# A cross-attention and mixture-of-experts kernel: another order of TensorE's attention slot, and an experts' stage with three parts, gates carried in the rows and grouped gathers

## The chip, the core and the metric

The kernel runs on one core of one Trainium2 chip. The metric is the device time of one execution in microseconds (us). TensorE is written PE, VectorE DVE, ScalarE ACT, GpSimd POOL and the DMA queue of SyncE SP, as the profile names them.

## What is computed

There are 64 batches of 128 rows and 128 columns. Each goes through cross-attention with 16 heads of 64 against its own 77 context rows, and then through a layer with eight routed experts, two for each row, and one shared expert.

```python
def attention(query, context, w_q, w_kv, w_out, b_out):      # 64 batches
    q = query @ w_q; k, v = jnp.split(context @ w_kv, 2, axis=-1)
    ...
    attn = jax.nn.softmax(jnp.einsum('bhqd,bhkd->bhqk', q, k) * 64 ** -0.5, axis=-1)
    return jnp.einsum('bhqk,bhkd->bhqd', attn, v)... @ w_out + b_out

def ffn(x2):                                                  # 8192 rows
    logits = x2 @ router_w.T
    _, idx = jax.lax.top_k(softmax(logits), 2)                # gate = the logit itself
    for e in range(8):
        h = silu(x2 @ w1[e].T) * (x2 @ w3[e].T)               # 128 -> 176
        moe_out = moe_out + gate[:, e:e + 1] * (h @ w2[e].T)
    return moe_out + (silu(x2 @ sw1.T) * (x2 @ sw3.T)) @ sw2.T

x = x + attention(layernorm(x), context, ...)
x = x + ffn(layernorm(x))
```

## The kernel before

The program is written by hand, engine by engine, with semaphores; the order on each engine is the order of the code.

**Attention** is a loop over slots t, one batch each. In slot t PE makes, in this order: the scores of batch t (`scores`, three matmul groups on `G` and `xTm`), the values (`values`), piece 0 of `G` for four batches ahead (`g_piece`, three matmuls each, one head for four batches at once), the product of the turned probabilities and the values for batch t-1 (`pv`), and the turns of `P` in four groups of four heads (`p_turn(0)` to `p_turn(3)`), between which lie the other three pieces of `G`, the projection `project(t)` (24 matmuls on `OT_hi` and `OT_lo`, line 1106 and on) and the turn of x and of the normed rows (`turn(t)`, line 1122 and on). The two PSUM banks `Q0` and `Q1` take the turns of `P` in the order 0, 1, 1, 0 and the turn of x in the bank of group 0, so `p_turn(2)` needs the bank of `p_turn(1)` back, which is free when DVE has made `pt_low(1)`, and `turn` needs the bank of group 0 back, which is free after `pt_low(0)`.

For each group ACT copies the high half of the turned `P` out of PSUM (`pt_high`), and DVE makes the low half (`pt_low`). DVE's slot is: maxima and differences of the scores (`piece_max`, `piece_sub`), `v_low`, the sums and the normed `O`, `pt_low(0)`, `pt_low(1)`, the residual of the projection (`residual`, line 809), the moments for both layer norms, a piece of the choice of experts (`choose`), `pt_low(2)`, `pt_low(3)`.

`O` of a batch is split by ACT (`O_hi`) and POOL (`O_lo`, line 511), and SP turns both halves with two transposing DMAs (`turn_heads`) into `OT_hi` and `OT_lo`, which `project` of the next slot but one waits for. POOL's slot also holds the two normed rows (`xln`, `x2f`), two indirect DMAs that scatter each row to its two experts' regions of `xs` (`scatter`, line 431), and in every eighth slot the places of eight batches in these regions (`members`, `place`); the turn of that slot takes `mh`, which `members` writes.

**The experts' stage** is a loop over iterations n of 512 rows each. The batches are taken in two parts, of 40 and 24 (`PART`). With the granules of 256 rows that each expert rounds up to, the parts have 24 and 16 iterations; 16 iterations of the shared expert follow, 56 in all. DVE makes the tables that say which rows belong to which expert (`tables`), all at the end of one slot for each part. In an iteration PE turns the loaded rows (`rows_turn`, eight transposes, copied out by DVE in `turned`, line 1016), makes the three up products (`up_C`, `up_A`, `up_B`) and, two iterations later (`LAG`), the down product. ACT applies silu (line 692 is the first of each iteration), DVE multiplies (`hidden_C`, `hidden_A`) and makes the low half of `hC` (`low_C`, line 1036), and POOL that of `hA` (`low`, line 532). `up_C` has one bank, which is free again after `hidden_C`. Results go to `ys` in DRAM. Rows are fetched back by indirect DMAs on POOL (`gather`, line 538), four an iteration and later six, between POOL's low halves, and DVE adds each, times its gate, to `X` (`mix`, line 1059).

## Time and profile before

| | |
|---|---|
| median of 3 runs | 1155.77 us (1154.19 to 1160.27) |
| the profiled execution, device time | 1151.32 us |
| its span, first to last instruction | 1149.5 us |
| PE busy, share of the span | 954.1 us, 83% |
| DVE busy | 898.5 us, 78% |
| ACT busy | 689.6 us, 60% |
| POOL busy | 758.9 us, 66% |
| granted PE clock, mean | 0.921 of full speed |

The profile is of one execution. Busy times are of an engine's own instructions; an instruction that only waits or issues a DMA does not count on SP. A share over the whole span is a mean over two stages that work differently, so the two are read apart.

### The profile page before, as it was taken

The numbers are of one execution on the slowest core, as the hardware profiler recorded it, in microseconds if no ns is written. First come the engines' busy times: TensorE is split into PE (matmuls) and PEld (weight loads), VectorE is DVE, ScalarE is ACT, GpSimd is POOL, SyncE is SP. The second block draws the span as 40 slices with busy tenths as digits, with TensorE's granted clock in tenths as the row PEclk, the third lists the DMA queues.
The fourth block names the chain that finished last, engine by engine and source line by source line (L and its number), as shares of the span: only waits on it lengthen the run. The fifth ranks groups of instructions, "written<-read, shape, count | busy, mean of one in ns | idle before, by whom it ended". The sixth has DMA issues, their size and how long they took to land.

```text
span 1149.5 us, 29498 instructions
## 1 busy us (share of the span) xinstructions
PE 954.1 (83%) x10016; PEld 775.2 (67%) x10016; DVE 898.5 (78%) x2026; ACT 689.6 (60%) x1454; POOL 758.9 (66%) x1052
## 2 busy tenths in 40 slices
PE   5867899999999998999995999885858876777564
PEld 5555778888787877887884887664747765544332
DVE  3676689998988988898998897883666766788576
ACT  3545677777776766777774676662647764453222
POOL 2232557658778767787776587777765257778785
PEclk9878899999999999999998999996889998888776
DMA  8052224533534433333333343642444444452242
GB/s 262 6 151 31 47 48 86 123 51 70 73 61 71 71 61 63 68 75 64 69 74 70 70 75 57 111 99 50 126 135 139 130 121 122 112 149 80 65 152 76
DMA packets 209713, 102.40 MB, mean 89 GB/s; under 512 B 143489, under 2 KB 201505, under 8 KB 208577
## 3 DMA queue, kind: packets, MB, share of 16 engines
q1 hardware_dynamic: 201376, 83.72, 33.4%
q0 software_dynamic: 8192, 16.79, 5.1%
q8 instruction: 86, 1.41, 0.5%
q14 instruction: 59, 0.48, 0.1%
HBM read 39.65 MB, written 31.46 MB: 62 GB/s over the span
## 4 chain that ended last, share of the span: by engine, by line
PE 44%; issue 14%; POOL 13%; DVE 11%; DMA 9%; another core or an unknown queue 4%; ACT 3%; SPq 1%; DVEq 0%; POOLq 0%; ACTq 0%
DMA OT_lo<-O_lo 8%; PE Q L1219 5%; PE S L1153 5%; PE W L1093 4%; POOL O_lo L511 4%; PE W L1094 3%; PE W L1095 3%; PE W L1106 3%; PE W L1108 3%; PE W L1107 3%; PE S L1206 2%; POOL Yr L538 2%; POOL xs L431 2%; DVE top L920 2%
## 5 line engine op out<-in xcount | busy, mean ns | idle before, releaser
L961 DVE TENSOR_TENSOR pt_lo<-Q,pt_hi 77x512 f16<-77x512 f32 x256 | 164.4, 680 | 39.8 <-ACT pt_hi L622 38.4
L511 POOL TENSOR_TENSOR O_lo<-O,O_hi 128x512 f16<-128x512 f32 x128 | 146.7, 1166 | 31.9 <-ACT O_hi L630 17.7
L622 ACT ACTIVATE pt_hi<-Q 77x512 f16<-77x512 f32 x256 | 144.4, 590 | 26.7 <-PE Q L1219 25.9
L431 POOL DMA_INDIRECT xs<-x2cat,pos x128 | 133.6, 1044 | 31.1 <-issue 31.1
L1219 PE MATMUL Q<-ident,P 128*77 128x128 f32 x1024 | 150.4, 280 | 1.8 <-ACT P L605 1.1
L538 POOL DMA_INDIRECT Yr<-ys,pos_y x128 | 126.8, 991 | 37.4 <-issue 32.6
L1153 PE MATMUL S<-G,xTm 128*128 128x462 f32 (+1 forms) x384 | 145.0, 513 | 0.6 <-ACT G L612 0.6
L1206 PE MATMUL S<-v_hi,pt_hi 96*128 96x65 f16 x1024 | 110.2, 200 | 31.1 <-DVE P L930 28.7
L1219 PEld LDWEIGHTS Q<-ident,P 128*77 128x77 f32 x1024 | 124.2, 151 | 3.4 <-issue 1.8
L1206 PEld LDWEIGHTS S<-v_hi,pt_hi 96*128 96x128 f16 x1024 | 96.9, 99 | 41.4 <-DVE P L930 33.8
L1106 PE MATMUL W<-wo_hi,OT_hi 128*128 128x128 f16 x512 | 93.1, 224 | 34.3 <-DMA OT_lo<-O_lo 34.0
L448 POOL TENSOR_TENSOR x2cat<-x2f,x2cat 128x128 f16<-128x128 f32 x64 | 27.6, 431 | 138.2 <-ACT x2cat L587 138.1
L579 ACT ACTIVATE xTm<-Q 128x264 f32<-128x264 f32 (+5 forms) x71 | 26.7, 375 | 152.4 <-PE Q L1130 108.0
L599 ACT ACTIVATE v_hi<-W 77x512 f16<-77x512 f32 x128 | 75.8, 594 | 61.6 <-PE W L1095 56.0
L605 ACT ACTIVATE P<-P 128x462 f32<-128x462 f32 (+1 forms) x192 | 97.5, 536 | 22.7 <-DVE P L930 22.4
L1207 PE MATMUL S<-v_lo,pt_hi 96*128 96x65 f16 x1024 | 109.6, 197 | 0.0
L1208 PE MATMUL S<-v_hi,pt_lo 96*128 96x65 f16 x1024 | 109.3, 197 | 0.0
L612 ACT ACTIVATE G<-W 128x308 f32<-128x308 f32 x252 | 105.1, 418 | 4.1 <-PE W L1095 3.5
L532 POOL TENSOR_TENSOR hA_lo<-hA,hA_hi 128x512 f16<-128x512 f32 x56 | 65.8, 1176 | 60.8 <-ACT hA_hi L706 59.6
L920 DVE TENSOR_REDUCE top<-S 128x6 f32<-128x462 f32 (+1 forms) x192 | 104.8, 572 | 0.9 <-PE S L1153 0.9
L930 DVE TENSOR_TENSOR P<-S,top 128x462 f32<-128x462 f32 (+1 forms) x192 | 104.7, 572 | 0.0
L1153 PEld LDWEIGHTS S<-G,xTm 128*128 128x128 f32 x384 | 68.6, 192 | 52.7 <-issue 52.7
(211 smaller groups left out, 3297.1 us busy)
## 6 DMA issues: line engine op xcount, KB each, us to landing
xg<-xs SPq DMA_DIRECT2D x80, 128.0 KB
ys<-ysb SPq DMA_DIRECT2D x40, 256.0 KB
xp<-x2cat SPq DMA_DIRECT2D x64, 64.0 KB, 1.5
xg<-xp SPq DMA_DIRECT2D x16, 256.0 KB
y_out<-X SPq DMA_DIRECT2D x16, 256.0 KB
X<-x_in SPq DMA_DIRECT2D x1, 2304.0 KB, 10.1
xs<-x2cat,pos POOLq DMA_INDIRECT x128
xs<-zero_in SPq DMA_DIRECT2D x16, 128.0 KB, 2.5
```

Of the source, the lines that this page charges most:

```text
L431: pool.indirect_dma_start(out=xs_d[0 if b < PART[0] else 1][:, :], out_offset=index(pos, b, k), in_=x2cat[:, b % RING, :], in_offset=None) ...
L511: pool.tensor_tensor(O_lo[:, half_], O[:, (t + 1) % 2, half_], O_hi[:, half_], ALU.subtract).then_inc(s["p_Olo"], 1)
L538: pool.indirect_dma_start(out=Yr[:, b % YR, k, :], out_offset=None, in_=ys_d[p][:, :], in_offset=index(pos_y, b, k)).then_inc(s[f"ga{b % Y ...
L622: act.activation(pt_hi[0:NK, j % 2, c * 512:(c + 1) * 512], QB[q_bank(j, c)][0:NK, :], ACT.Copy).then_inc(s["a_PThi"], 1)
L920: dve.tensor_reduce(top[:, j % 2, lo:hi], SB[p][:, 0:(hi - lo) * NK].rearrange("p (h k) -> p h k", k=NK), AX.X, ALU.max).then_inc(s["d_max ...
L961: dve.tensor_tensor(pt_lo[0:NK, j % 2, c * 512:(c + 1) * 512], QB[q_bank(j, c)][0:NK, :], pt_hi[0:NK, j % 2, c * 512:(c + 1) * 512], ALU.s ...
L1106: pe.matmul(WB[2][:, 0:D], OT_hi[:, c, :], wo_hi[:, c, :], start=(c == 0), stop=False)
L1153: pe.matmul(SB[p][:, 0:(hi - lo) * NK], xTm[:, j % 2, 0:NQ], G_flat[:, ds((half_ * GB + j) * HK + lo * NK, (hi - lo) * NK)], start=True, s ...
L1206: pe.matmul(out, ph, v_hi[:, b, h, :], start=True, stop=False)
L1207: pe.matmul(out, ph, v_lo[:, b, h, :], start=False, stop=False)
L1208: last = pe.matmul(out, pl, v_hi[:, b, h, :], start=False, stop=True)
L1219: last = pe.transpose(QB[q_bank(j, c)][0:NK, i * NQ:(i + 1) * NQ], P[:, j % 2, h * NK:(h + 1) * NK], ident[:, :])
```

## The change

In the attention slot three engines' code is put in another order:

- PE: `p_turn(1)`, pieces 2 and 3 of `G`, `turn`, `p_turn(2)`, `project`, `p_turn(3)`. Before it was `p_turn(1)`, piece 2, `project`, `turn`, piece 3, `p_turn(2)`, `p_turn(3)`.
- ACT takes piece 3 of `G` ahead of the copy of the turned x.
- DVE's residual moves from behind `pt_low(1)` to the head of the next slot.

For the experts:

- There are three parts, of 24, 24 and 16 batches, with 16, 16 and 12 iterations; with the 16 shared ones, 60 in all. `tables` is made in six pieces, one at the end of each of six slots; the scaling of the gates moves from `tables` to `choose`.
- A row in `xs` is 264 numbers of two bytes and no longer 256: the gate travels with it. POOL copies the gate into the row ahead of each scatter (`set_gate`, two copies of one column a slot), and the second scatter of a batch goes one slot later than the first. The result is multiplied by the gate where it leaves PSUM: by ACT in four pieces, or by DVE for odd iterations of the first part.
- The shared expert's rows are loaded by a transposing DMA, without PE's turns and DVE's copies. The ring of loaded rows has six places for four, and a load waits for the result of six iterations back, where it waited for the turn of four back.
- POOL makes the low half of `hA` in the first 16 iterations only, and DVE afterwards. After its slots POOL does nothing but 128 gathers, four batches to a group, and DVE adds a group with two wide additions at iterations that `add_at` gives (one group in 2.75 iterations).
- The down product uses two banks in turn from iteration 9 on, and PE reads the next iteration's table entries ahead of the down product.

```diff
-PART = [40, 24]
+PART = [24, 24, 16]
+XC = 264
...
# PE, slot(t)
                 if gon:
                     g_piece(2)
+                if gon:
+                    g_piece(3)
+                if any(turns(t)):
+                    turn(t)
+                if now:
+                    p_turn(2)
                 if on(t, 2, LAST):
                     project(t)
-                if any(turns(t)):
-                    turn(t)
-                if gon:
-                    g_piece(3)
                 if now:
-                    p_turn(2); p_turn(3)
+                    p_turn(3)
...
# DVE, slot(t)
+                if on(t, 3, NB + 3):
+                    residual(t - 1)
                 if on(t, 0, NB):
                     piece_max(0); piece_max(1); piece_sub(0); piece_max(2); piece_sub(1); piece_sub(2)
...
-                if on(t, 2, LAST):
-                    residual(t)
...
-                if t in TAB_SLOT:
-                    tables(TAB_SLOT.index(t))
+                for p in range(NP):
+                    if on(t - TAB_SLOT[p], 0, TAB_PIECES):
+                        tables(p, t - TAB_SLOT[p])
...
# DVE, experts
+            def low_A(n):
+                wait(dve, "g_hA", n + 1)
+                wait(dve, "f_y", n - HR + 1)
+                dve.tensor_tensor(hA_lo[:, n % HR, :], hA[:, n % 2, :], hA_hi[:, n % HR, :], ALU.subtract).then_inc(s["e_loA"], 1)
...
+            def add_gathered(q):
+                gathered(dve, q)
+                if add_at[q] >= shared_at(q):
+                    wait(dve, "e_X", ORDER.index(q) + 1)
+                for k in range(2):
+                    wait(dve, "e_add", 2 * q + k)
+                    dve.tensor_tensor(X4(q), X4(q), Yr[:, q % YR, k, :], ALU.add).then_inc(s["e_add"], 1)
...
# POOL
+            def scatters(t):
+                one, two = t - S_SCATTER, t - S_SCATTER - 1
+                if on(two, 0, NB):
+                    set_gate(two, 1)
+                if on(one, 0, NB):
+                    set_gate(one, 0)
+                if on(two, 0, NB):
+                    pool.wait_ge(s["p_gate"], 2 * two + 2 + (two + 1 < NB))
+                    scatter(two, 1)
+                if on(one, 0, NB):
+                    pool.wait_ge(s["p_gate"], 2 * one + 1)
+                    scatter(one, 0)
...
+            for q in range(NS):
...
+                if q >= YR:
+                    pool.wait_ge(s["e_add"], 2 * (q - YR + 1))
                 for k in range(2):
...
+                    for i in range(GB):
+                        gather(q, k, i)
...
# SP, load_rows(n), shared expert
-                sp.dma_start(xg[:, n % XG, :, :], xp_d[k * NT:(k + 1) * NT, :].rearrange("(i p) n -> p i n", p=128)).then_inc(ring, 16)
+                sp.dma_start(turned_in(n), xp_d[k * NT:(k + 1) * NT, :], transpose=True).then_inc(ring, 16)
```

On PE, the end of an attention slot stands like this before, from the last matmul of the projection to the scores of the next slot (W, Q and S are PSUM banks; `xln` and `x2f` are the rows that `turn` turns).

```order
L1108 MATMUL W<-wo_hi,OT_lo 128x128
L1122 MATMUL Q<-ident,xln 128x128
L1125 MATMUL Q<-ident,x2f 128x128
L1130 MATMUL Q<-rw,xTm 128x8
L1093 MATMUL W<-cg_hi,a_hi 128x308
L1094 MATMUL W<-cg_lo,a_hi 128x308
L1095 MATMUL W<-cg_hi,a_lo 128x308
L1219 MATMUL Q<-ident,P 77x128 x8
L1153 MATMUL S<-G,xTm 128x462 x2
```

And so in the change, from piece 3 of `G` to the first matmuls of the projection, and from its last one to the scores.

```order
L1191 MATMUL W<-cg_hi,a_hi 128x308
L1192 MATMUL W<-cg_lo,a_hi 128x308
L1193 MATMUL W<-cg_hi,a_lo 128x308
L1220 MATMUL Q<-ident,xln 128x128
L1223 MATMUL Q<-ident,x2f 128x128
L1226 MATMUL Q<-rw,xTm 128x8
L1315 MATMUL Q<-ident,P 77x128 x4
L1204 MATMUL W<-wo_hi,OT_hi 128x128
...
L1206 MATMUL W<-wo_hi,OT_lo 128x128
L1315 MATMUL Q<-ident,P 77x128 x4
L1249 MATMUL S<-G,xTm 128x462 x2
```

The eight turns of `P` that stood together behind the projection are now four on either side of it, and `turn` with `p_turn(2)` stands ahead of it.

On DVE, a slot with a piece of the tables reads so in the change, from `pt_low(1)` to the first maxima of the next slot.

```order
L1048 TENSOR_TENSOR pt_lo<-Q,pt_hi 77x512 x2
L900 BN_STATS bn<-X 128x6
L903 BN_STATS bn<-X 128x6
L909 BN_AGGR mv<-bn 128x2
L911 BN_AGGR mv<-bn 128x2
L1048 TENSOR_TENSOR pt_lo<-Q,pt_hi 77x512 x2
L980 TENSOR_TENSOR ctx_raw<-ctx_raw 1x256
L981 TENSOR_REDUCE ctx_raw<-ctx_raw 1x32
L982 TENSOR_TENSOR ctx_raw<-kc,ctx_raw 1x32
L983 TENSOR_SCALAR ctx_raw<-ctx_raw 1x32
L891 SCALAR_TENSOR_TENSOR X<-W,so,xb 128x128
L1007 TENSOR_REDUCE top<-S 128x6 x2
```

The table's piece (lines 980 to 983, in `ctx_raw`) and the residual (line 891) now stand between `pt_low(3)` and the next maxima.

In the experts' stage DVE has these rows for one iteration before, with the additions of gathered rows.

```order
L1016 COPY xT<-Q 128x1024
L1036 SCALAR_TENSOR_TENSOR hC_s<-hC,fs,hC_s 48x512
L1023 TENSOR_TENSOR hC<-W,siluC 48x512
L1030 SCALAR_TENSOR_TENSOR hA<-S,fs,siluA 128x512
L1059 SCALAR_TENSOR_TENSOR X<-Yr,best,X 128x128 x4
```

And these in the change, for a routed iteration of the second part without an addition.

```order
L1104 COPY xT<-Q 128x1024
L1125 SCALAR_TENSOR_TENSOR hC_s<-hC,fs,hC_s 48x512
L1131 TENSOR_TENSOR hA_lo<-hA,hA_hi 128x512
L1111 TENSOR_TENSOR hC<-W,siluC 48x512
L1119 SCALAR_TENSOR_TENSOR hA<-S,fs,siluA 128x512
```

The low half of `hA` (line 1131) came to DVE from POOL, and the additions went from every iteration to one group in 2.75.

## Rows read from the trace of the kernel before

**Rows 1.** Busy time by stretch (stretch, length, engines' busy time, PE clock, DMA share, GB/s).

```profile
149.00:759.60 610.60, 572.67 (x6442) 476.65 (x6441) 534.93 (x1370) 430.86 (x996) 450.59 (x698) 0.99 0.39 74
759.60:794.20 34.60, 19.72 (x222) 16.11 (x221) 18.55 (x44) 13.34 (x25) 24.23 (x36) 0.69 0.31 66
794.20:884.80 90.60, 67.51 (x746) 57.66 (x745) 57.55 (x101) 50.76 (x85) 62.26 (x74) 0.89 0.42 122
884.80:934.50 49.70, 44.35 (x554) 39.67 (x553) 38.69 (x49) 38.14 (x60) 13.84 (x12) 1.00 0.45 129
934.50:1131.30 196.80, 132.52 (x1099) 88.05 (x1097) 141.82 (x238) 77.79 (x122) 151.17 (x149) 0.83 0.39 111
```

**Rows 2.** The scores' matmuls (line 1153) in that stretch, six recorded a slot.

```profile
149.00:759.60 610.60, 123.02 (x330) 58.22 (x331) 0.99 0.39 74
```

**Rows 3.** The first silu of an iteration (line 692) by stretch.

```profile
884.80:934.50 49.70, 8.19 (x12) 1.00 0.45 129
934.50:1131.30 196.80, 18.28 (x27) 0.83 0.39 111
```

**Rows 4.** PE's timeline in an undisturbed slot (start, duration, instruction).

```profile
577.91 0.64 PE L1219 MATMUL Q<-ident,P 128*77 128x128 f32 x4
...
579.67 0.23 PE L1106 MATMUL W<-wo_hi,OT_hi 128*128 128x128 f16 x1
...
581.03 0.28 PE L1122 MATMUL Q<-ident,xln 128*128 128x128 f32 x1
...
581.91 1.04 PE L1219 MATMUL Q<-ident,P 128*77 128x128 f32 x8
582.78 2.24 PE L1153 MATMUL S<-G,xTm 128*128 128x462 f32 x6
```

**Rows 5.** DVE's timeline in the same slot (in brackets: idle time, and what ended it).

```profile
574.21 1.17 DVE L920 TENSOR_REDUCE top<-S 128x6 f32<-128x462 f32 x2
...
579.92 1.27 DVE L961 TENSOR_TENSOR pt_lo<-Q,pt_hi 77x512 f16<-77x512 f32 x2
581.65 0.35 DVE L809 SCALAR_TENSOR_TENSOR X<-W,so,xb 128x128 f32<-128x128 f32 x1 [0.45 <-PE W L1108]
...
584.93 1.17 DVE L920 TENSOR_REDUCE top<-S 128x6 f32<-128x462 f32 x2
```

**Rows 6.** ACT's timeline in the same slot.

```profile
578.59 0.59 ACT L622 ACTIVATE pt_hi<-Q 77x512 f16<-77x512 f32 x1 [0.19 <-PE Q L1219]
```

**Rows 7.** Who waited for whom, 149 to 760 us (total, times, longest).

```profile
PE W L1106 <- DMA OT_lo<-O_lo: 25.6, 23, 2.4
```

**Rows 8.** POOL's timeline, a slot with places and the undisturbed slot.

```profile
339.22 0.33 POOL L406 TENSOR_TENSOR mh<-pk 128x64 f16<-128x64 f32 x1
...
573.99 2.29 POOL L511 TENSOR_TENSOR O_lo<-O,O_hi 128x512 f16<-128x512 f32 x2 [0.30 <-ACT O_hi L630]
...
580.18 0.96 POOL L431 DMA_INDIRECT xs<-x2cat,pos  x1 [0.30 <-issue]
```

**Rows 9.** DVE's timeline, first and last instruction of the second part's tables (23 in all).

```profile
840.88 0.45 DVE L875 TENSOR_TENSOR ctx_raw<-base,kc 128x8 f32<-128x8 f32 x1
...
849.19 0.24 DVE L912 TENSOR_SCALAR best<-best,fs 128x48 f32<-128x48 f32 x1
```

**Rows 10.** DVE's costliest groups, 884 to 934 us (busy, mean ns; idle before).

```profile
L1036 DVE SCALAR_TENSOR_TENSOR hC_s<-hC,fs,hC_s 48x512 f16<-48x512 f32 x13 | 13.9, 1072 | 0.4
L1016 DVE COPY xT<-Q 128x1024 f16<-128x1024 f16 x13 | 9.0, 692 | 8.4 <-PE Q L1259 8.4
```

**Rows 11.** DVE's costliest groups, 941 to 985 us.

```profile
L1036 DVE SCALAR_TENSOR_TENSOR hC_s<-hC,fs,hC_s 48x512 f16<-48x512 f32 x6 | 4.5, 745 | 0.2
...
L1030 DVE SCALAR_TENSOR_TENSOR hA<-W,fs,siluA 128x512 f32<-128x512 f32 x3 | 2.3, 751 | 0.1
```

**Rows 12.** POOL's groups, 941 to 985 us.

```profile
L538 POOL DMA_INDIRECT Yr<-ys,pos_y x25 | 24.2, 968 | 6.6 <-issue 6.1 <-DVE X L1059 0.2
L532 POOL TENSOR_TENSOR hA_lo<-hA,hA_hi 128x512 f16<-128x512 f32 x6 | 6.9, 1158 | 6.8 <-ACT hA_hi L706 6.7
```

More of the change, by code:

```diff
@@ L723, in _ @@
                     gate_A(n)
+                if n > 0 and LAST + n <= TAIL:
+                    slot(LAST + n)
         @block.vector
@@ L865, in choose, with tables @@
                     first_of_ties(1).then_inc(s["d_pick"], 1)
-            def tables(p):
+                    dve.tensor_scalar(best[:, c, :], best[:, c, :], fs[:, 15:16], None, ALU.mult).then_inc(s["d_gate"], 1)
+            def tables(p, piece):
                 c, g = P_END[p], PGRAN[p]
@@ L1069, in _ @@
+            turned(0)
+            for n in range(max(NI + LAG + 2, n_end)):
+                if n + 1 < NR:
                     turned(n + 1)
-                if n == 0:
-                    residual(LAST)
                 if on(n - 1, 0, NI):
                     low_C(n - 1)
+                if on(n - 1, LOW_POOL, NI):
+                    low_A(n - 1)
+                if on(n - LAG - 1, 0, NR) and not y_on_act(n - LAG - 1):
+                    result_out(n - LAG - 1)
+                if on(n - LAG - 1, NR, NI):
+                    shared_add(n - LAG - 1 - NR)
+                for q in range(NS):
+                    if add_at[q] == n:
+                        add_gathered(q)
@@ L1076, in _ @@
                     hidden_A(n)
-                if on(n - LAG, NR, NI):
-                    shared_add(n - LAG - NR)
-                for b in gathers.get(n - 1, ()):
-                    mix(b, min(max(n - LAG - NR + 1, 0), NS))
+                if n > 0 and LAST + n <= TAIL:
+                    slot(LAST + n)
         @block.tensor
@@ L1250, in rows_turn @@
             def rows_turn(n):
-                pe.wait_ge(s[f"xg{n % XG}"], sum(32 if m < NR else 16 for m in range(n % XG, n + 1, XG)))
+                rows_loaded(pe, n)
                 if n == 0:
```

384 lines of the change are left out of this document (216 added, 168 removed).

## The prediction

> **What bounds the kernel now.** I read the stages apart first [rows 1]. From the scores of batch 8 to those of batch 63 the span holds 610.6 us, and PE is busy for 572.7 of them at 0.99 of its clock: 94%. The 330 recorded matmuls of the scores are six a slot, so this is 55 slots [rows 2] of 11.10 us. The reader is to see that PE sets the pace there, and that little more than half a us a slot is idle. The timeline of one slot without a stall shows what an undisturbed one takes: DVE's last maxima start at 574.21 and the next at 584.93, and PE's next scores at 582.78, with no idle time noted in PE's rows; DVE, on the other hand, waits 0.45 us for the projection [rows 4, 5]. So PE leads and DVE has a little slack. Of what lies on PE, the longest wait is named in the waits: 25.6 us in 23 slots for the turned `O_lo` [rows 7].
>
> The experts' stage is another kernel. In 884.8 to 934.5 twelve iterations take 49.7 us, 4.14 each, with PE busy for 89% [rows 1, 3]. From 934.5, where the gathers start, 27 iterations take 196.8 us, 7.29 each, and PE is busy for 67% [rows 1, 3]. POOL is busy for 151 of the 197: it makes the low half of `hA`, on which the down product waits, and the gathers between. 27 iterations at the earlier pace would take 112 us, so some 85 us lie there. That is the largest thing in the profile that a change could take.
>
> **Attention: a new loop.** The order on PE takes the projection out of the way of `turn` and gives `OT_lo` about 1.3 us more (`turn` and piece 3, 581.03 to 581.91, and half of the eight turns behind them [rows 4]). But `p_turn(2)` needs its bank back, and that is free after `pt_low(1)`. In the slot shown `pt_low(1)` ends at 579.92 + 1.27 = 581.19 and `p_turn(2)` starts at 581.91 [rows 4, 5]: the bank is free 0.7 us before PE comes. In the new order PE comes without the projection ahead of it, 1.36 us earlier (579.67 to 581.03) [rows 4], and waits. What then follows is a loop. From the end of `pt_low(1)`: a handover to PE, 0.05 (ACT's copy starts 0.04 after the turn's end, 577.91 + 0.64 against 578.59) [rows 4, 6]; `p_turn(2)`, half of the 0.87 between 581.91 and 582.78, 0.44; the projection 1.36; from the start of `p_turn(3)` to ACT's copy 0.68 (577.91 to 578.59); the copy and a handover 0.59 + 0.04; `pt_low(3)` 0.64; the residual, which now stands there, 0.35, of which the next overlaps some 0.08 (584.93 is where the next starts, and DVE's rows run into each other); then DVE from its first maxima to the end of `pt_low(1)`, 581.19 - 574.21 = 6.98, without a wait in it [rows 4 to 6]. The sum is 11.05 us. PE's own work is 572.7 / 55 = 10.4 [rows 1], so the loop decides: 55 x 11.05 = 608 us. The 25.6 us of waits for `OT_lo` go, and come back as about 0.65 us a slot in front of `turn` and `p_turn(2)`. Bounds: 10.6 a slot if part of the chain overlaps, 11.3 if every handover costs another 0.05.
>
> DVE's tables lie in that loop too, behind `pt_low(3)`. The second part's tables took 849.43 - 840.88 = 8.55 us with stalls in them [rows 9]; I take 7.5 for each of the two tables that fall into these slots, bounds 7 and 8.6: 15 us. The old one, at the end of one slot, goes with the 610.6.
>
> POOL's `mh` is the other wait. `O_lo` starts about 3.7 us after `pt_low(1)` (2.53 to ACT's copy of group 3 by the terms above, then two copies of 0.59 each), and from its start to the end of the second scatter are 581.14 - 573.99 = 7.15 us [rows 8]. Two gate copies are new. No row shows them; the smallest POOL row here is 0.33 and nothing is the least, so 0 to 0.7, and I take 0.5. `members` 0.33 follows [rows 8]. That is 11.7 us after `pt_low(1)`, 0.65 after the next one, where `turn` in a slot with places wants it; with some 0.4 us of matmuls on `mh` behind it, `p_turn(2)` is 1.1 us late in six slots: 7 us. Together 608 + 15 + 7 = 630, 19 us more than now. The stretch 759.6 to 794.2 I leave at its 34.6: the copy of x on ACT no longer waits for the projection, and POOL has more to do.
>
> **Experts.** First 16 iterations: 90.6 us now [rows 1], of which DVE's 8.55 us of tables and what waits behind them go. POOL now needs 1.16 + 0.15 for the low half, 0.96 + 0.30 for each of two scatters and 0.5 for the gates, 4.35 us [rows 8, 12], more than PE's 4.14. 16 x 4.35 = 70, and 10 for the start with its waits on POOL: 80, bounds 74 and 90.
>
> From iteration 16, POOL's low half is DVE's. An iteration on DVE: the copy of x 0.69, `low_C` 0.75 (1.07 as long as POOL's low half runs beside it, 0.745 where it is gathers), two products of 0.75, the low half at 0.75 by the nearest row with two inputs of that width [rows 10, 11], 3.7; and a group's two additions, 512 columns wide, at the same 0.75, 1.5 in 2.75 iterations, 0.55. That is 4.2, just over PE's 4.14. In shared iterations the copy of x and PE's turns go and an addition of the same length comes. 43 iterations to the start of the last one: 181 us. Bounds: 4.0 and 4.8.
>
> The end: from the last silu 6.5 us of DVE until the additions of group 13, then eight gathers for group 15 at (24.2 + 6.1) / 25 = 1.21 us [rows 12], 10; their landing, additions and the store 6.5: 23 (18.2 now). Over all, 128 gathers at 1.21 are 155 us and have some 190: not the bound. The stage is 80 + 181 + 23 = 284 us, where 1149.5 - 794.2 = 355.3 are now.
>
> **The sum.** 149.0 + 630 + 34.6 + 284 = 1097.6 us of span, where it is 1149.5 (149.0 us ahead of batch 8 unchanged): 52 less. The profiled execution took 1151.3, so 1099; against the median of 1155.77, 0.4% above it, the same ratio of 0.955 gives 1103.
>
> **The rivals.** *The loop does not form*, because PE still comes after `pt_low(1)`: then a slot is about 10.4, 36 us less, 1067. Against it stands that every term has a row. 0.13.
>
> *DVE does not keep 4.2 us.* It is busy for 78% of 884.8 to 934.5 and for 72% behind it [rows 1], and would be at nearly all of its time; every wait on ACT between `hidden_A` and `low_A` adds. At 0.6 us an iteration it is 26 us more, 1129. 0.17.
>
> *The turned load is slow.* The trace has no transposing DMA from DRAM; the nearest is that of `O_lo`, of the same size, which made PE wait 2.4 us at most [rows 7]. At 8 us for each of 16, 3.8 above the iteration, 61 us come back: 1164, no gain. 0.04.
>
> *The other side: gathers held up by DVE.* All 128 stand in one row on POOL from about iteration 19, at some 906 us. If each has to wait for a DVE instruction of 0.75 with two inputs in SBUF, its pitch is 2.0 and they end at 1162, with the end behind them 1169. At a pitch of 1.85 it is the time of now: that decides. Rows speak against it: in the stretch of gathers `low_C`, with two such inputs, keeps 745 ns and the gather 968 ns [rows 11, 12]; only beside POOL's own low half does `low_C` take 1072 [rows 10]. 0.04. The Trainium skill, page "SBUF — State Buffer", section "Who interferes with whom", says that a VectorE instruction with two SBUF inputs contends with a GpSimd instruction that reads SBUF, and that the second to issue is blocked until the first has finished. The trace agrees for the low half, with 1072 against 745 ns, and shows no such thing for the gathers; by the rule the low half's move to DVE is a gain, and were the gathers such readers, this rival would hold.
>
> **How the numbers follow.** The forecast's own case, 1080 to 1122, has 0.55, and 0.07 is left for what I do not see. The range goes past the first two rivals, from 1065 to 1135. A measurement of this kernel tells about 0.5% from no change. Faster are the forecast's case, the first two rivals and 0.05 of what is left: 0.90. The last two rivals end at about 1160 and above; with the other 0.02 they are 0.04 for the same and 0.06 for slower.
>
> **What would show it.** Right: scores 11.0 us apart; PE idle in front of `turn` or `p_turn(2)`, ended by DVE's `pt_lo`; no wait for `OT_lo`; the slot after the old tables gone; iterations of 4.2 us throughout, no growth where the gathers start; DVE over 90% there. Wrong: slots of 10.3; iterations over 4.8; gathers more than 1.85 us apart; PE waiting for loaded rows.

## The result

The changed kernel takes 1248.86 us (median of 10 runs, 1246.44 to 1256.59) where the kernel before takes 1153.65 on the same chip: a ratio of 1.083, 95% interval 1.080 to 1.086. It is 8.3% slower, where 4.5% faster was predicted, and the time lies outside the range of 1065 to 1135. The profiled execution took 1249.5 us, with a span of 1247.7.

The windows of the changed kernel, cut at the scores of batch 8, the scores of batch 63, the first silu of iterations 0, 16 and 59, and the end (columns as in [rows 1], the engines in the order PE, its weight loads, DVE, ACT, POOL; [rows 1] has one cut more, at iteration 28).

```profile
146.30:800.50 654.20, 602.52 (x6442) 496.86 (x6441) 552.62 (x1390) 441.70 (x994) 462.78 (x787) 0.96 0.36 69
800.50:838.10 37.60, 22.16 (x223) 18.73 (x222) 22.29 (x50) 13.71 (x25) 24.54 (x37) 0.66 0.36 73
838.10:935.40 97.30, 70.78 (x749) 59.98 (x748) 64.72 (x106) 49.66 (x98) 61.62 (x101) 0.88 0.37 103
935.40:1224.40 289.00, 195.68 (x1707) 141.88 (x1705) 169.60 (x240) 141.18 (x289) 121.34 (x126) 0.81 0.43 108
1224.40:1247.70 23.30, 5.57 (x63) 4.60 (x61) 9.95 (x15) 2.72 (x4) 11.28 (x12) 0.60 0.35 114
```

Term by term (the rows of the attention are split with the slots' starts, read from the scores):

| Term | predicted | measured |
|---|---|---|
| ahead of batch 8 | 149.0 | 146.3 |
| 55 slots, the loop alone | 608 | 55 x 11.08 = 609.4 |
| slots with places | 7 | 5 x 0.91 = 4.6 |
| DVE's tables in the attention | 15 | the rest of 654.2: 40.2 |
| to the first silu | 34.6 | 37.6 |
| iterations 0 to 15 | 80 | 97.3 |
| iterations 16 to 58 | 181 | 289.0 |
| the end | 23 | 23.3 |
| span | 1097.6 | 1247.7 |

So the loop and the end came as forecast, and the places at 0.9 us a slot where 1.1 was put. The span is 150 us longer than forecast: 108 of them lie in the 43 iterations from 16 on, 25 in the tables, 17 in the first 16 iterations.

**The loop** is there. PE's timeline in slot 43, which has no stall but the loop's, and DVE's two low halves ahead of it. In brackets stand idle time and what ended it: "issue" where the profile shows nothing that the engine waited for, "remote" where it shows a signal but not its sender.

```profile
566.99 1.27 DVE L1048 TENSOR_TENSOR pt_lo<-Q,pt_hi 77x512 f16<-77x512 f32 x2
```

```profile
567.73 0.33 PE L1220 MATMUL Q<-ident,xln 128*128 128x128 f32 x1 [0.40 <-DVE pt_lo L1048]
...
568.41 0.63 PE L1315 MATMUL Q<-ident,P 128*77 128x128 f32 x4
568.88 0.22 PE L1204 MATMUL W<-wo_hi,OT_hi 128*128 128x128 f16 x1
...
570.67 1.33 PE L1249 MATMUL S<-G,xTm 128*128 128x462 f32 x3
```

PE waits 0.40 us in front of the turn for DVE's low half of P, and the slots follow each other at 11.08. The wait is for `pt_low(0)`, the first of the two instructions, which is what `turn` needs: `p_turn(2)` then starts when the turn is done, at 568.41, 0.15 us after `pt_low(1)` has ended (568.26). The 25.6 us of waits for the turned `O_lo` [rows 7] are no longer in PE's list for this stretch; in their place stand these two (total, times, longest):

```profile
PE Q L1220 <- DVE pt_lo L1048: 22.0, 46, 2.2
PE S L1302 <- DVE P L1017: 14.4, 14, 2.6
```

**The tables.** The second row above belongs to the slots with pieces of tables and to those right behind them. Here is DVE at the end of one such slot, and PE behind it:

```profile
463.05 0.69 DVE L1048 TENSOR_TENSOR pt_lo<-Q,pt_hi 77x512 f16<-77x512 f32 x1 [1.10 <-ACT pt_hi L701]
463.65 0.21 DVE L974 TENSOR_TENSOR ctx_raw<-ctx_raw,kc 128x64 f32<-128x64 f32 x1
...
464.15 1.02 DVE L977 TENSOR_TENSOR ctx_raw<-ctx_raw,kc 1x256 f32<-1x256 f32 x1
465.21 0.41 DVE L978 TENSOR_REDUCE ctx_raw<-ctx_raw 1x32 f32<-1x256 f32 x1
465.65 0.35 DVE L891 SCALAR_TENSOR_TENSOR X<-W,so,xb 128x128 f32<-128x128 f32 x1
```

```profile
467.69 0.20 PE L1302 MATMUL S<-v_hi,pt_hi 96*128 96x65 f16 x1 [0.94 <-DVE P L1017]
```

The piece takes DVE 2.0 us (463.65 to 465.65), of which PE stands idle for about one; but the slot takes 15.0. Most of the rest is the clock. Six slots without pieces (28 to 33, cut where six slots of 11.08 us end) beside the six with the first table (35 to 40):

```profile
369.00:435.50 66.50, 62.78 (x703) 51.62 (x702) 57.80 (x151) 47.76 (x109) 49.91 (x83) 1.00 0.40 67
447.40:536.50 89.10, 77.27 (x698) 64.17 (x697) 73.35 (x174) 50.44 (x110) 52.58 (x87) 0.85 0.25 52
```

The same 700 matmuls keep PE busy 14.5 us longer, because the granted clock fell to the lower of its two levels (1.2 GHz) for a part of each of these slots (0.77 to 0.89 slot by slot, mean 0.85). That is two thirds of the 22.6 us; idle time is the other third. Before, the whole table cost one slot of 22.74 us (scores at 616.56 and 639.30), 12 more than its neighbours.

DVE's own time for this table has also grown: its 22 instructions take 14.2 us together, where the same ones take 6.1 in tables_slack below. All six pieces start within 0.1 us of POOL's `O_lo`, and several of their instructions that begin beside it take about as long as one of its two halves. So it is in PE's slot 38, where the first two did 32 numbers each:

```profile
493.35 2.28 POOL L584 TENSOR_TENSOR O_lo<-O,O_hi 128x512 f16<-128x512 f32 x2 [1.34 <-ACT O_hi L709]
```

```profile
493.39 1.15 DVE L985 TENSOR_SCALAR tab<-ctx_raw 1x32 int32<-1x32 f32 x1
494.57 1.10 DVE L986 SCALAR_TENSOR_TENSOR tab<-ctx_raw 1x32 int32<-1x32 f32 x1
```

**The experts' stage.** Hardly any of the 108 us shows up as a wait of PE that the program asks for: PE's waits for a named engine or load come to 36.7 us in these 43 iterations, and to 38.2 in a kernel without gathers (no_gathers, below), which takes 92.5 us less. PE's idle stretches that end with "issue" come to 56 us here, and to none there. Iteration 25, POOL (the first and last of eight gathers), PE, SP and DVE in turn:

```profile
997.56 0.95 POOL L609 DMA_INDIRECT w_raw<-ys,pos_y  x1 [19.82 <-DVE X L1157]
998.82 0.96 POOL L609 DMA_INDIRECT w_raw<-ys,pos_y  x1 [0.30 <-issue]
...
1006.39 0.96 POOL L609 DMA_INDIRECT w_raw<-ys,pos_y  x1 [0.30 <-issue]
```

```profile
1003.36 0.27 PE L1191 MATMUL W<-xT,wC_hi 128*128 128x256 f16 x1 [0.18 <-issue]
1004.79 0.27 PE L1192 MATMUL W<-xT,wC_hi 128*128 128x256 f16 x1 [1.17 <-issue]
1005.50 0.27 PE L1193 MATMUL W<-xT,wC_lo 128*128 128x256 f16 x1 [0.45 <-issue]
1006.24 0.27 PE L1191 MATMUL W<-xT,wC_hi 128*128 128x256 f16 x1 [0.47 <-issue]
1008.35 0.37 PE L1192 MATMUL W<-xT,wC_hi 128*128 128x256 f16 x1 [1.84 <-issue]
1009.09 0.38 PE L1193 MATMUL W<-xT,wC_lo 128*128 128x256 f16 x1 [0.37 <-issue]
1009.26 0.42 PE L1191 MATMUL S<-xT,w1A_hi 128*128 128x256 f16 x1
```

```profile
1000.52 0.37 SPq L386 DMA_DIRECT2D ys<-ysb  x1
1004.76 1.43 SPq L374 DMA_DIRECT2D xg_late<-xs  x2
1010.46 0.37 SPq L386 DMA_DIRECT2D ys<-ysb  x1
```

```profile
1006.23 0.75 DVE L1119 SCALAR_TENSOR_TENSOR hA<-W,fs,siluA 128x512 f32<-128x512 f32 x1 [4.39 <-remote]
```

No matmul here has a wait between it and the one before, yet all but the last come 0.7 to 2.1 us apart where they came 0.11 apart in the iteration before. SP's pair of load issues takes 1.43 us instead of 0.93. DVE's product starts 4.4 us after DVE is free (its last instruction ends at 1001.83), and its inputs were there by then (the up product's last matmul at 1000.12, the silu from 1000.94 to 1001.62). It begins some four gathers into the run and ends 1.7 us after the end of the last, when PE's matmuls follow each other again without gaps (0.21 apart, at the lower clock). This recurs with the other groups of eight, which start some 20 us apart. Within a group the gathers keep a pitch of 1.26 us.

The kernel before shows the same, where mostly four gathers stood between two of POOL's low halves; these rows of POOL (the last of eight gathers between 968 and 979, one low half among them), ACT and PE I had not read:

```profile
978.15 0.94 POOL L538 DMA_INDIRECT Yr<-ys,pos_y  x1 [0.30 <-issue]
```

```profile
980.19 0.68 ACT L692 ACTIVATE siluC<-W,fs 48x512 f32<-48x512 f32 x1 [5.26 <-remote]
```

```profile
974.18 0.27 PE L1094 MATMUL S<-xT,w3A_hi 128*128 128x256 f16 x1 [1.09 <-issue]
```

The first 16 iterations are 17 us over. These are PE's waits in them for rows of x from POOL, for POOL's `mh` and for loaded rows; that for `mh` is in iteration 7, and nearly all of the rest falls in the first three iterations (they take 25.6 us, 12.5 above three of the forecast's 4.35).

```profile
PE Q L1233 <- POOL mh L456: 6.9, 1, 6.9
PE Q L1223 <- POOL x2f L514: 4.7, 2, 4.2
PE Q L1356 <- DMA xg_late<-xs: 3.1, 1, 3.1
...
PE Q L1356 <- DMA xg_early<-xs: 2.1, 2, 1.8
```

### The profile page after: what moved, and what is told of

Its sections match the earlier page's. It is cut to its first block, busy times and chain, and to the rows that moved or that the text cites. A ratio compares the mean times of both kernels' runs of the same rounds, so it can differ in the third digit from the quotient of the medians.

```text
span 1247.7 us, 30302 instructions
## 1 busy us (share of the span) xinstructions
PE 1003.6 (80%) x10072; PEld 808.0 (65%) x10072; DVE 913.8 (73%) x2010; ACT 725.2 (58%) x1574; POOL 731.0 (59%) x1141
## 3 DMA queue, kind: packets, MB, share of 16 engines
q8 instruction: 87, 1.43, 0.5%
## 4 chain that ended last, share of the span: by engine, by line
PE 33%; DVE 29%; issue 16%; POOL 7%; ACT 5%; DMA 3%; another core or an unknown queue 3%; DVEq 2%; SPq 1%; POOLq 0%; ACTq 0%
PE S L1249 7%; PE Q L1315 6%; DVE P L1017 6%; DVE top L1007 5%; DVE v_lo L1024 4%; DVE pt_lo L1048 3%; DVE O L1041 3%; PE W L1204 2%; PE W L1205 2%; PE W L1206 2%; POOL w_raw L609 2%; DVEq L224 2%; PE W L1193 1%; PE Q L1220 1%
## 5 line engine op out<-in xcount | busy, mean ns | idle before, releaser
L1048 DVE TENSOR_TENSOR pt_lo<-Q,pt_hi 77x512 f16<-77x512 f32 x256 | 170.2, 682 | 115.2 <-ACT pt_hi L701 114.3
L701 ACT ACTIVATE pt_hi<-Q 77x512 f16<-77x512 f32 x256 | 151.4, 593 | 128.3 <-PE Q L1315 127.0
L609 POOL DMA_INDIRECT w_raw<-ys,pos_y x128 | 126.1, 985 | 170.3 <-DVE X L1157 121.9
L1315 PE MATMUL Q<-ident,P 128*77 128x128 f32 x1024 | 170.3, 293 | 9.1 <-DVE pt_lo L1048 2.9
L691 ACT ACTIVATE G<-W 128x308 f32<-128x308 f32 x252 | 102.2, 420 | 4.0 <-PE W L1193 3.9
L1304 PEld LDWEIGHTS S<-v_hi,pt_lo 96*128 96x128 f16 x1024 | 100.6, 101 | 0.0
L1303 PEld LDWEIGHTS S<-v_lo,pt_hi 96*128 96x128 f16 x1024 | 100.3, 103 | 0.0
L1191 PE MATMUL W<-cg_hi,a_hi 96*128 96x308 f32 x252 | 92.0, 365 | 9.7 <-issue 9.6
## 6 DMA issues: line engine op xcount, KB each, us to landing
xs<-zero_in SPq DMA_DIRECT2D x3, 1056.0 KB, 10.9
```

Source lines behind the costliest of these rows:

```text
L609: pool.indirect_dma_start(out=Yr[:, q % YR, k, i * D:(i + 1) * D], out_offset=None, in_=ys_d[batch_part(b)][:, :], in_offset=index(pos_y, ...
L701: act.activation(pt_hi[0:NK, j % 2, c * 512:(c + 1) * 512], QB[q_bank(j, c)][0:NK, :], ACT.Copy).then_inc(s["a_PThi"], 1)
L1048: dve.tensor_tensor(pt_lo[0:NK, j % 2, c * 512:(c + 1) * 512], QB[q_bank(j, c)][0:NK, :], pt_hi[0:NK, j % 2, c * 512:(c + 1) * 512], ALU.s ...
L1303: pe.matmul(out, ph, v_lo[:, b, h, :], start=False, stop=False)
L1304: last = pe.matmul(out, pl, v_hi[:, b, h, :], start=False, stop=True)
L1315: last = pe.transpose(QB[q_bank(j, c)][0:NK, i * NQ:(i + 1) * NQ], P[:, j % 2, h * NK:(h + 1) * NK], ident[:, :])
```

## The experiments

All start from the changed kernel. The stages are those of the windows above; the ratio is to the kernel before, run beside each; "one" is a single execution. They ran on several chips, on which the kernel before took 1144 to 1159 us, so kernels are compared by the ratio and stages by their profiles.

| Kernel | batches 8 to 63 | it. 16 to 58 | end | time | ratio (95%) |
|---|---|---|---|---|---|
| changed | 654.2 | 289.0 | 23.3 | 1248.86 | 1.083 (1.080 to 1.086) |
| no_gathers | 655.8 | 196.5 | 13.6 | 1144.12 | 0.992 (0.990 to 0.995) |
| three_each | 653.6 | 251.3 | 23.1 | 1212.99 | 1.052 (1.050 to 1.054) |
| two_each | 653.9 | 191.7 | 69.5 | 1197.18 | 1.038 (1.036 to 1.040) |
| old_slot | 645.3 | 288.8 | 22.4 | 1244.12 | 1.079 (1.075 to 1.083) |
| tables_slack | 618.2 | 282.7 | 26.6 | 1205.44 | 1.051 (1.046 to 1.057) |
| tables_whole | 637.6 | 268.2 | 24.7 | 1219.19 | 1.064 (1.058 to 1.069) |
| half_rows | 650.9 | 293.7 | 27.5 | 1255.87 | 1.094 (1.089 to 1.100) |
| slack_two | 617.9 | 192.6 | 69.4 | 1158.75 | 1.011 (1.006 to 1.016) |
| late | 616.7 | 189.7 | 69.1 | 1156.49 | 1.011 (1.008 to 1.013) |
| five_in_two | 618.4 | 194.7 | 44.6 | 1135.30 | 0.993 (0.991 to 0.995) |
| edges | 616.7 | 189.5 | 45.9 | 1133.53 | 0.985 (0.982 to 0.988) |
| edges_three | 618.2 | 199.5 | 36.7 | 1133.19 | 0.983 (0.980 to 0.986) |
| plain | 654.0 | 197.3 | 17.9 | 1153.21 | one (1159.25 before) |
| burst | 689.5 | 288.1 | 23.2 | 1283.94 | one (1159.25 before) |

**no_gathers: is it the gathers?**

```diff
-                if q >= YR:
-                    pool.wait_ge(s["e_add"], 2 * (q - YR + 1))
-                for k in range(2):
-                    for i in range(GB):
-                        gather(q, k, i)
...
             def add_gathered(q):
-                gathered(dve, q)
```

> The changed kernel without its 128 gathers: POOL issues none, DVE adds what lies in the ring without waiting for them (so the routed part of the result is left out of the sum). Theory A, gathers that follow each other at 1.26 us hold up the other engines' instruction queues: PE's idle gaps that nothing in the profile explains (58 us after 955 us in the changed kernel) vanish, DVE's and SP's with them, iterations 16 to 58 take 4.2 to 4.4 us (185 us where the changed kernel took 289), the end shrinks to about 9 us, and the time is 1248.9 - 104 - 14 = 1130 us. Rival B, DVE's own chain or the loads bound these iterations: they stay above 6 us each, and only the end shrinks, 1230 us. Rival C, half and half (the clock's fall without the gaps is half of it): about 1180 us.

Its window of iterations 16 to 58:

```profile
939.30:1135.80 196.50, 158.33 (x1705) 123.68 (x1704) 166.82 (x238) 137.50 (x288) 6.75 (x9) 0.97 0.47 121
```

92.5 us of the 108 go with the gathers, and 9.7 at the end. PE is busy with the same matmuls for 158.3 us instead of 195.7 (clock 0.97 against 0.81), so 37 of the 92.5 are the clock's fall and 55 are idle time. Theory A holds. The time is 14 us over its 1130: the end takes 13.6 where 9 was put, and iteration 16 takes 13.4 because its rows come late, without which the iterations are at 4.4.

**three_each and two_each: the pace.** Both wait on PE's marks ahead of a gather; two_each has `('f_C', 'f_B')[g % 2]`, `g // 2` and `PACE = 4.0`.

```diff
         PACE = 2.75
+        FIRST_G = ROUTED[0] + LAG + 1
...
+                        g = (2 * q + k) * GB + i
+                        wait(pool, ('f_C', 'f_A', 'f_B')[g % 3], min(FIRST_G + g // 3 + 1, NI))
                         gather(q, k, i)
```

> The changed kernel with the same 128 gathers, none taken away, but each one waits for one of PE's three marks of an iteration (end of the up product's C, A and B), so three an iteration, some 1.4 us apart, with no run of eight. Theory A1, only the unbroken run of more than four or five gathers holds up the queues, and a short break after each is enough: iterations of 4.3 us, 43 of them 185 us, end about 23 us, time 1145 us. Theory A2, what counts is the rate of gathers, and 0.7 a us is as bad as 0.8: iterations of 6 to 7 us as now, 1235 to 1250 us. Rival B (DVE or loads bound the iterations): as now, 1240 us.

> As three_each, but two gathers an iteration (behind the marks of C and B, some 2.1 us apart), and DVE's additions planned every fourth iteration instead of every 2.75. Some 44 gathers are left when the iterations end, and then follow each other at 1.26 us: 55 us. Theory A1 and A2 alike: no queue is held up, iterations of 4.3 us, 43 of them 185 us, end 61 us: 1248.9 - 104 + 38 = 1183 us. If iterations here are short and in three_each long, the rate is what counts. Rival B: iterations over 6 us and the longer end, 1280 us.

With two gathers an iteration the 43 iterations take 191.7 us, as without any: a few gathers are free. What two_each gives back is its end, 69.5 us for the gathers left over.

three_each takes 251.3 us, 5.8 an iteration, and this number mixes two things. Its gathers kept PE's marks only at first. In iterations 19 to 23, where they did and DVE had nothing to add, an iteration took 5.0 us on average, against 4.2 in two_each and 4.3 in no_gathers: so three spread ones are too many as well, by some 0.7 us. From 983 us on POOL had to wait for DVE's additions, since there is room for two groups of gathered rows only,

```profile
POOL w_raw L610 <- DVE X L1160: 54.1, 10, 8.0
```

and made up for it in unbroken runs of five to nine gathers (from 1003 us on). There single iterations take 8 to 11 us.

**half_rows and plain: what in a gather?** Both leave out a part of the computation: half_rows half of the gathered rows, plain the choice of rows.

```diff
-                pool.indirect_dma_start(out=Yr[:, q % YR, k, i * D:(i + 1) * D], out_offset=None, in_=ys_d[batch_part(b)][:, :],
-                                        in_offset=index(pos_y, b, k)).then_inc(s[f"ga{q % YR}"], 16)
+                at = index(pos_y, b, k).ap
+                pool.indirect_dma_start(out=Yr[0:64, q % YR, k, i * D:(i + 1) * D], out_offset=None, in_=ys_d[batch_part(b)][:, :],
+                                        in_offset=bass.IndirectOffsetOnAxis(ap=at[0:64, :], axis=0)).then_inc(s[f"ga{q % YR}"], 16)
```

> The changed kernel with gathers of the first 64 rows each (half of the gathered rows is left out of the sum), as many gathers in the same unbroken runs. Theory I, what holds up the queues is a cost of each gather, whatever its rows: PE's unexplained gaps stay, iterations 16 to 58 take above 6 us, time 1225 to 1250 us. Theory R, it goes by the rows (their descriptors): half of them is as two full gathers an iteration, the gaps vanish, iterations of 4.5 us, time 1249 - 95 = about 1155 us.

```diff
-                pool.indirect_dma_start(out=Yr[:, q % YR, k, i * D:(i + 1) * D], out_offset=None, in_=ys_d[batch_part(b)][:, :],
-                                        in_offset=index(pos_y, b, k)).then_inc(s[f"ga{q % YR}"], 16)
+                row = 2 * NQ * (b - sum(PART[:batch_part(b)])) + k * NQ
+                pool.dma_start(Yr[:, q % YR, k, i * D:(i + 1) * D], ys_d[batch_part(b)][row:row + NQ, :]).then_inc(s[f"ga{q % YR}"], 16)
```

> The changed kernel with each of the 128 gathers replaced by a plain transfer of as many bytes (128 rows of 512 bytes, at a fixed place in the same tensor) issued by POOL, so the rows that come are not the routed ones. Theory P, any transfer that POOL makes itself does it: gaps as now, 1235 to 1255 us, if POOL's pitch is as short. Theory X, only the indexed form does it: no gaps, iterations of 4.4 us, 1248.9 - 95 = about 1155 us.

```profile
932.70:1226.40 293.70, 187.59 (x1693) 137.20 (x1694) 165.94 (x237) 140.38 (x289) 118.28 (x128) 0.82 0.36 92
```

```profile
936.20:1133.50 197.30, 158.26 (x1695) 123.78 (x1696) 167.41 (x238) 137.19 (x289) 67.19 (x126) 0.97 0.62 158
```

Half the rows give nothing back (first row): it goes by the gather, not by its bytes or rows. Plain transfers of the same bytes from POOL, issued 0.5 us apart, cost nothing (second row: 197.3, as without gathers). So it is not any transfer that POOL issues. What the two runs do not separate is the indexed form and POOL's own time for it: a gather keeps POOL busy for 0.95 us, a plain transfer for about 0.53, and its run of eight is over in 4.2 us:

```profile
997.89 4.21 POOL L610 DMA_DIRECT2D w_raw<-ys  x8 [9.42 <-DVE X L1157]
```

**burst: does it belong to the experts' stage?**

```diff
+                if t in (20, 22, 29):
+                    first = 10 * (20, 22, 29).index(t)
...
+                        pool.indirect_dma_start(out=extra[:, i % 6, :], out_offset=None, in_=xs_d[0].rearrange("r (a b) -> (r a) b", b=8),
+                                                in_offset=bass.IndirectOffsetOnAxis(ap=where[:, 0:1], axis=0)).then_inc(s[f"gx{i % 6}"], 16)
```

> The changed kernel with three runs of ten further gathers (by a list of equal indices, 16 bytes a row, into a spare tile that nobody reads) on POOL in attention slots 20, 22 and 29, behind its low half of O, where no other gathers go. POOL is some 12 us late there, so PE will wait for POOL's rows in the next slot in any case. Theory G, any unbroken run of gathers does it: from the fifth gather on, PE, DVE, ACT and SP issue instructions about 0.7 us apart with gaps that no wait explains. Rival S, it takes the experts' stage: no such gaps between PE's matmuls while the ten gathers go, only waits for POOL after.

POOL's first and last gather of the second run, and what ACT and DVE did:

```profile
296.78 1.07 POOL L594 DMA_INDIRECT extra<-xs,where  x1 [0.17 <-issue]
...
308.13 0.94 POOL L594 DMA_INDIRECT extra<-xs,where  x1 [0.30 <-issue]
```

```profile
311.25 0.59 ACT L712 ACTIVATE pt_hi<-Q 77x512 f16<-77x512 f32 x1 [12.43 <-remote]
```

```profile
302.61 0.19 DVE L1046 RECIPROCAL rec<-S 128x5 f32<-128x5 f32 x1 [3.65 <-remote]
...
311.19 0.19 DVE L1046 RECIPROCAL rec<-S 128x5 f32<-128x5 f32 x1 [7.94 <-remote]
```

The rows are 16 bytes, no load or store of the experts goes on, and ACT stands until 311.2, some 2 us after the last gather's end at 309.07, and so does DVE but for two instructions at 302.6. PE shows gaps of 0.3 to 0.7 us between matmuls there. Theory G, with one difference: here DVE's and ACT's hold-ups start two gathers in, not five. Each run cost the attention some 12 us (689.5 against 654.2), but that is no price of the hold-up, since POOL's own work behind the ten gathers comes 12 us late as well.

**old_slot: what is the new order worth?** PE's order, ACT's and the residual as before; the core of the edit:

```diff
                 if gon:
                     g_piece(2)
+                if on(t, 2, LAST):
+                    project(t)
+                if any(turns(t)):
+                    turn(t)
                 if gon:
                     g_piece(3)
-                if any(turns(t)):
-                    turn(t)
                 if now:
-                    p_turn(2)
-                if on(t, 2, LAST):
-                    project(t)
-                if now:
-                    p_turn(3)
+                    p_turn(2); p_turn(3)
```

> The changed kernel with the attention slot of before: PE in the order projection, turn, third G piece, the two turns of P; ACT's copy of x ahead of the third G copy; DVE's residual behind the second low half of P. Tables in six pieces, gates in the rows, parts and experts' stage as changed. Theory A, the new order trades the wait for the turned low half of O against a loop through DVE, and is worth little either way: slots without tables 10.8 to 11.1 us, batches 8 to 63 within 15 us of the changed kernel's 654, time 1235 to 1255 us. Rival D, the new order is what makes the attention 44 us longer: batches 8 to 63 take 615 us and the time is about 1208 us.

645.3 us against 654.2: the new order loses 9 us in these profiles and is a small part of the loss. By the time of the whole kernel the difference is not clear of the intervals (1.079 against 1.083). Slots without a stall take 10.2 to 10.9 in the old order and 11.08 in the new, and the old order still waits 21 us for `OT_lo`; the slots behind those with places take 14.0.

**tables_slack and tables_whole: where DVE's tables stand.**

```diff
                 if on(t, 0, NB):
-                    pt_low(2); pt_low(3)
+                    pt_low(2)
+                for p in range(NP):
+                    if on(t - TAB_SLOT[p], 0, TAB_PIECES):
+                        tables(p, t - TAB_SLOT[p])
+                if on(t, 0, NB):
+                    pt_low(3)
...
-                for p in range(NP):
-                    if on(t - TAB_SLOT[p], 0, TAB_PIECES):
-                        tables(p, t - TAB_SLOT[p])
```

> The changed kernel, with each piece of DVE's tables between the last two low halves of P (where DVE waits 1.1 to 1.3 us for ACT's copy in the changed kernel's slots) instead of behind the last one. Theory T, a piece at the slot's end lies whole in the loop that sets the slot, makes PE wait, and the waits cost PE its clock for 3 to 7 us a time: ten slots with pieces take 144 us where ten without take 111 (40 us with those that follow); in the new place most of a piece lies in DVE's wait, slots with pieces take 11.3 to 12.3, and the time is 1249 - 30 = about 1219 us. Rival, the pieces delay the last low half of P just as much, and the next batch's first product with it: 1245 us.

> The changed kernel with the six pieces of a table in one slot, as before the change. Theory T: what costs is not DVE's 7 us of tables but the number of stalls, each with its fall of the clock; one long stall costs what it cost before, 12 us a table in the attention, 24 for two where the pieces cost 40: time about 1233 us, and the third table, in the experts' stage, adds up to 8: 1233 to 1241. Rival, cutting is cheaper: 1249 or above.

The slots of the first table in tables_slack, and the first instruction of its piece that took 1.15 us in the changed kernel:

```profile
446.80:514.30 67.50, 63.78 (x698) 52.26 (x697) 64.00 (x173) 48.21 (x110) 52.94 (x87) 1.00 0.33 68
```

```profile
480.16 0.16 DVE L985 TENSOR_SCALAR tab<-ctx_raw 1x32 int32<-1x32 f32 x1
```

67.5 us for six, where the changed kernel took 89.1, at a full clock: the same instructions, 36 us less over the attention. In one slot each (tables_whole, `TAB_PIECES = 1`) two tables cost 16.6 us less than in pieces. The sizes are near those of theory T on both counts. But the new place does two things at once: the piece lies in DVE's wait for ACT, and it no longer meets POOL's `O_lo`. DVE's time for the first table is 14.2 us in the changed kernel, 8.3 in tables_whole, where only the first instructions run beside `O_lo`, and 6.1 here. What each of the two is worth no run separates. tables_whole also has shorter iterations from 16 on (268.2). Its edges (the ends of the experts' regions in `xs`, on which SP puts zeros with eight stores a part) are cleared five iterations sooner; that takes 7 us from iteration 16 and costs about as much in iteration 10 (the first 16 iterations take 104.4 us, against 97.3). The other 14 of the 21 I did not trace.

**slack_two, late, five_in_two, edges, edges_three: the cures together.** slack_two is tables_slack with two_each's pace. late clears the third part's edges in iteration 21, edges two by two in 17 to 23. five_in_two and edges pace five gathers in two iterations:

```diff
+        def gather_at(g):
+            mark, later = (('f_C', 0), ('f_B', 0), ('f_y', 0), ('f_A', 1), ('f_y', 1))[g % 5]
+            return mark, ROUTED[0] + LAG + 1 + g // 5 * 2 + later
...
+                if n in (17, 19, 21, 23):
+                    clear_edges(2, n - 17, n - 15)
```

> Both cures in one kernel that computes everything: the tables' pieces between the last two low halves of P, and two gathers an iteration. If the two add up, the 52 us that two_each gained and the 30 us expected of tables_slack give 1249 - 52 - 30 = 1167 us; if the pieces' place is worth nothing, 1197 us. It isn't expected to beat the kernel before, since 44 gathers still follow the last iteration.

> slack_two with one thing moved: SP clears the edges of the third part (eight stores, 5.6 us of issue on SP's queue, behind which the rows of iteration 16 came 8 us late) in iteration 21 instead of 15. Theory: iteration 16, 12.5 us in slack_two, falls to 5, nothing else changes, 1158.75 - 7 = 1152 us by the scale of slack_two (ratio 1.005). Rival: SP was late there for another reason (its waits for the copied results), and the ratio stays at 1.011.

> late, with five gathers in two iterations instead of four, spread over PE's marks (1.2 to 2.5 us apart), and DVE's additions planned from them. Theory A1 (there is a number of gathers an iteration up to which no queue is held up, and it lies between two and three): iterations of 4.5 us, 28 gathers left at the end instead of 46, 20 to 23 us less than late: 1130 us, below the kernel before. Theory A2 (above two an iteration each further gather costs the other engines about the 1.3 us that it saves at the end, as three_each against two_each): within 8 us of late.

> five_in_two, with SP clearing the third part's edges two at a time in iterations 17, 19, 21 and 23, behind the load of rows, where late issued all eight in iteration 21 and made the rows of iteration 22 4.4 us late (9.5 us for that iteration). Theory, SP's queue has room for two stores of 0.7 us in an iteration, and not for eight: iteration 22 falls to 4.5, 5 us less, ratio 0.988 to the kernel before. Rival, another wait of SP comes in its place: 0.993 as now.

> edges, with three gathers in each shared iteration (from iteration 45), where PE and DVE run fewer instructions and POOL's marks are some 1.2 us apart; 18 gathers are left at the end instead of 28, 12 us less there. Theory A1', the queues bear more gathers where fewer other instructions are run: shared iterations stay at 3.7 to 4.1 us and the time is 10 to 12 us below edges. Theory A2, above about 0.6 gathers a us the queues fall behind whatever else runs: shared iterations of 5 us and more, and 0 to 5 us above or below edges.

The two cures add up within the intervals (1.011, where the sum of the two gains gives 1.006). late, which was to reach 1.005, only moved the loss and stayed at 1.011: iteration 16 fell from 12.5 to 5.0 us, and iteration 22 rose from 4.3 to 9.7, where the rows came late instead. Five gathers in two iterations still cost the iterations nothing (194.7 and 189.5), and take 25 us from the end: 0.993, the first version that computes everything and lies below the kernel before. edges takes the late rows away as well: iteration 22 takes 4.3 and the ratio is 0.985. Three gathers in the shared iterations stretch 15 of these from 59.4 to 68.2 us and shorten the end by 9: no gain. In time that is theory A2; an iteration of 4.5 us lies between the two theories, and here too some gathers fell behind and went in runs of four and six.

```profile
896.30:1085.80 189.50, 156.40 (x1695) 121.97 (x1696) 166.21 (x234) 138.27 (x289) 107.55 (x108) 1.00 0.62 155
1085.80:1131.70 45.90, 5.33 (x65) 4.49 (x62) 13.35 (x20) 2.59 (x5) 28.25 (x29) 0.58 0.29 88
```

These are edges' iterations 16 to 58, 4.41 us each at a clock of 1.00, and its end, in which 28 gathers are left.

## Why the prediction was wrong

**The attention loop** was right in its size, 11.08 us a slot against 11.05, and in its kind: PE waits for DVE's low half, and no wait for `OT_lo` is left. One link was another. The prediction closed the loop through `pt_low(1)` and `p_turn(2)`; PE waits for `pt_low(0)` in front of `turn` (22.0 us in 46 waits, against 0.8 in front of the turns of P), and the turn on PE (567.73 to 568.41) stands where the second low half was put (0.64). The two ways differ by some 0.1 us, so this did not touch the sum. The places took 0.9 us a slot against 1.1, in five slots and not six.

**The tables** failed in size: 7.5 us a table, DVE's time for it, where the two cost 40. The term took a us of DVE in the loop for a us of the slot, and DVE's time from a table made in one go. The rows show two things that it left out. DVE needs 14.2 us for a table in pieces, because each piece meets POOL's `O_lo`; that is outside the bounds of 7 to 8.6. And two thirds of the loss in these slots is PE's clock, which fell once in each of the six slots behind waits of about 1 us; six slots with short waits cost more of it than one with a long wait. tables_slack shows that the pieces' place is the cause, and tables_whole that their number counts; how much is the meeting with `O_lo` and how much the missing slack stays open.

**Iterations 0 to 15** failed in size: 80 against 97.3, outside the bounds of 74 to 90. The 10 us for the start were nearly right: the first three iterations took 12.5 us more than three of 4.35, with waits of PE for `x2f` and for loaded rows of 9.6 us among them. What had no term is PE's wait of 6.9 us for `mh` in iteration 7. And 4.35 us an iteration, a sum of POOL's work, was too small: the other twelve took 4.9. No run here changed that, so the cause is read from the waits and not shown.

**Iterations 16 to 58** is the step that lost the prediction. Of DVE, "4.2, just over PE's 4.14" held within its bounds of 4.0 and 4.8: the kernel does 4.4 with five gathers in two iterations (edges) and 4.6 without any (no_gathers, 4.4 but for the late rows of iteration 16). What failed is the sentence behind it: "128 gathers at 1.21 are 155 us and have some 190: not the bound." It counted gathers as POOL's time alone. In unbroken runs they hold up PE, ACT, DVE and SP, and 92.5 of the 108 us go with them. In the kernel before, the growth from 4.14 to 7.29 us an iteration [rows 1, 3] was put down to POOL's low half behind the gathers; its own trace has the hold-ups of ACT and PE shown above, ended by "remote" and "issue", and no named wait explains them. With the low half gone from POOL nothing broke up the runs of gathers any more, so the change made eight in a row out of mostly four.

**The rivals.** "Gathers held up by DVE" named the right instruction, and had the direction the wrong way round: the gathers keep their 1.26 us, and DVE, ACT, PE and SP are held up by them. The Trainium skill, page "SBUF — State Buffer", section "Who interferes with whom", on which that rival drew, speaks of DVE and GpSimd at shared ports, and its table gives ACT ports of its own. No run here shows the gathers blocked, and ACT too stood for 12.43 us in burst, so by that table the hold-up is no matter of those ports. "The turned load is slow" was wrong: shared iterations without an addition take 3.7 us where the gathers allow it (no_gathers, two_each). "DVE does not keep 4.2" is worth 0.2 to 0.4 us an iteration, late rows included. "The loop does not form" was wrong.

What stays open is how a run of gathers by index holds up the other engines; the runs show when it does, not through what.

## What to carry to other kernels

Count a gather by index as a cost to the other engines too, and pace it: up to a rate, here five in two iterations of 4.4 us, it was free, and above that each further one cost the iterations about 1.3 us (edges_three) to 1.6 (three_each) for some 1.3 that it saved at the end. In a trace, gaps ended by "issue" or "remote" on several engines at once can have one cause, to be looked for on the engine that is not waiting. Small work put into a loop without slack cost its stall here plus the clock's fall after it, and more where it ran beside an instruction that lengthened it. Its place (here between the last two low halves of P) was worth more than the splitting.

## What the hardware showed that was not expected

- From 2 to 5 gathers into an unbroken run at 1.26 us, PE, ACT, DVE and SP issue instructions 0.7 us apart or not at all, until some 2 us after the end of the run's last gather. It shows in the experts' stage (iteration 25) and in the attention (burst).
- It goes by the gather: 64 rows instead of 128 (293.7 against 289.0 us), and 16 bytes a row instead of 512 (burst), do the same. Plain transfers by POOL of the same bytes, which take POOL half as long, do not (197.3).
- Five gathers in two iterations of 4.4 us cost nothing; three in an iteration cost 0.7 us while they kept their pace (5.0 us an iteration against 4.3), and more once they fell behind and went in runs.
- One or two waits of PE of about 1 us in a slot of some 15 us were followed by the lower clock: 14.5 us more of busy time over six slots.
- DVE's small instructions beside POOL's `O_lo` took up to 1.15 us where they take 0.16 elsewhere: 14.2 us for a table against 6.1.
